# Graph attention: the maxima of a group's visits kept in PSUM instead of SBUF

## The chip, the cores and the metric

The kernel runs on one core of a Trainium2 chip. The metric is the device time of one execution in microseconds, the median of several runs. The engines are named as in the profile: PE (matrix products), PEld (its weight loads), DVE (vector), ACT (scalar), POOL (GpSimd) and SP (which issues transfers). SBUF is the large on-chip memory that all of these read; PSUM is the small one that PE writes its products to, in eight banks of 512 four-byte columns per partition, and that DVE and ACT can read and write. POOL cannot reach it.

## The reference

Two layers of a graph network run over 12,500 nodes of 64 features and 212,500 edges. Layer 0 sends typed messages along the edges, adds them per node and applies a gated update. Layer 1, where the change lies, is attention over the edges of each source node. Cut to that:

```python
feat = jnp.concatenate([x[src], edge_weights, x[dst]], axis=1)
h = jax.nn.relu(feat @ W_att1.T + b_att1)
scores = (h @ W_att2.T + b_att2)[:, 0]
m = jax.ops.segment_max(scores, src, num_segments=num_nodes)
e = jnp.exp(scores - m[src])
denom = jax.ops.segment_sum(e, src, num_segments=num_nodes)
alpha = e / denom[src]
msg = jax.ops.segment_sum(alpha[:, None] * lin_x[dst], src, num_segments=num_nodes)
```

The segment maximum is what the changed lines compute a part of.

## The kernel before

The kernel first normalizes the nodes, sorts the edges and builds tables; then it adds up layer 0's messages, updates the nodes, writes for every edge a row (its part of the attention's hidden layer and the node's features) to DRAM in the order of the source nodes, and then runs the attention stage, from about 4950 us to 7010 us. A last stage applies the gated update of layer 1.

The attention stage works on *visits*. Nodes lie in windows of 128, edges in tiles of 128, and a visit is one tile seen from one window. Four visits are a group (`GV`), and the function `tick` of each engine handles one group in each of its stages: 444 ticks, in a hardware loop whose body writes out six of them (`CS`), 74 bodies. In one tick an engine works on up to seven different groups, one per stage, and the groups' buffers rotate over six slots. The order of the instructions on each engine is the order in which `tick` names them. Engines wait for one another by semaphores alone (`after_c`), and DVE waits for its own earlier results by a semaphore too (`ch.do` marks an instruction, `ch.need` waits for it).

The order on DVE in one tick, with the lines of the profile:

- L1981 makes the mask of stage 0 (512 columns). It waits for POOL's L847, which subtracts the window's base from the edges' source numbers.
- L1966, four times in a tick and spread over its first half, adds one visit's sums to the running sums `acc`: one stream from `acc` in SBUF, one from PSUM bank 6 or 7, and the one-column factor `C_cr` from SBUF. Each waits for the one before.
- L1994, after the first of them, adds up three parts of a maximum from PSUM bank 5, columns 0 to 11, where PE's L1378 has written them.
- L2001, after the second, reduces PSUM bank 4 (four visits of 128 columns) to four maxima, `C_tm`.
- L2011, after the third, runs the scan of the running maximum: each new maximum is the larger of the visit's own (`C_tm`) and the one before it plus a penalty (`C_pen`, large and negative where a new window begins). Its start value is the last column of the scan before, from `C_mn`. It waits for L2001's mark.
- The fourth L1966 follows, then L1975 twice and L1970 four times, which score the edges of the visits of stage 1. L1970 reads two streams from SBUF. After the third tick of a body L2032 copies one column.

POOL, in one tick: L847 and L849 for stage 0; L855 to L862, which split a score into three parts; L867 and L869, the exponent's argument; L872, which multiplies the rows by the weights, 260 columns, both streams from SBUF, after ACT's L1081 has made the weights; L880 to L889, which split the scan's result into three parts for PE and wait for the scan. Then L847 of the next tick. PE's L1378 of the next tick waits for L889.

The scan and what leads to it, in `tick` of DVE:

```python
m_tm = ch.do(v.tensor_reduce(C_tm[:, t3, :], four(bank[4], P), AX.X, ALU.max))
...
ch.need(m_tm)
after_c(dve, c_pen, t3, j3)
after_c(dve, c_new, t3, j3, 1)
after_c(dve, c_mn, t3, j3, CS - 1)
v.tensor_tensor_scan(C_mn[:, 1 + k:1 + k + GV], C_pen[:, t3, :], C_tm[:, t3, :], C_mn[:, k:k + 1],
                     ALU.add, ALU.max).then_inc(c_new, 1)
```

Of the kernel before, what the change touches and what calls it, by code (L numbers as in the profile page):

```python
# [5 lines left out]
P = 128  # L6
# [19 lines left out]
GV = 4  # L26
# [4 lines left out]
CS = 6  # L31
# [103 lines left out]
def build(nc, x, src, dst, attr, etype, edge_matrix, w_ih0, w_hh0, b_ih0, b_hh0,  # L135
          w_att1, b_att1, w_att2, b_att2, w_lin, b_lin, w_ih1, b_ih1, w_hh1, b_hh1, out):
    f32, i32, bf16, u16 = mybir.dt.float32, mybir.dt.int32, mybir.dt.bfloat16, mybir.dt.uint16
    ALU = mybir.AluOpType
    ACT = mybir.ActivationFunctionType
    AX = mybir.AxisListType  # L140
# [16 lines left out]
    def regs(engine, tab, v, top, n=GV):  # L157

        _, r = nc.values_load_multi_w_load_instructions(
            tab[0:1, ds(v, n)], engines=(engine,), min_val=0, max_val=top,  # L160
            skip_runtime_bounds_check_because="the table's entries are bounded when it is made")
        return r

    def per_group(t, a):

        return t.unsqueeze(2).to_broadcast([P, GV, a])

    with ctx:
# [80 lines left out]
        def part(t, n, limit):  # L249
            at[0] += n  # L250
            assert at[0] <= limit, at[0]
            return t[:, at[0] - n:at[0]]
# [42 lines left out]
        def marks(n=NS):  # L295
            return part(ring, n * GV, RING).rearrange("p (s u) -> p s u", s=n)
# [39 lines left out]
        C_parts = part(ring, CS * PARTS * GV // 2, RING).bitcast(bf16).rearrange("p (s k) -> p s k", s=CS)  # L336
        C_kl = part(ring, CS * GV // 2, RING).bitcast(bf16).rearrange("p (s u) -> p s u", s=CS)
        C_mp = part(ring, CS * GV * PARTS // 2, RING).bitcast(bf16).rearrange("p (s u k) -> p s u k", s=CS, u=GV)
        C_raw, C_s, C_r, C_tm, C_pen, C_mo, C_mr, C_df, C_cr, C_mg, C_z, C_d, C_p = (marks(CS) for _ in range(13))
        C_zero, C_step = part(ring, GV, RING), part(ring, GV, RING)  # L340
        C_mn = part(ring, 1 + CS * GV, RING)
        at[0] = 0
# [28 lines left out]
        bank = [banks[:, j * BANK:(j + 1) * BANK] for j in range(8)]  # L371

        bank_b = [b.bitcast(bf16) for b in bank]

        def four(b, k):
            return b[:, 0:4 * k].rearrange("p (u k) -> p u k", u=4)
# [4 lines left out]
        def two(b, k):  # L381
            return b[:, 0:2 * k].rearrange("p (u k) -> p u k", u=2)
# [149 lines left out]
        def after_c(eng, s, t, j, back=0, incs=1):  # L532

            after(eng, s, t, j, back, CS, incs)
# [916 lines left out]
        def _(dve):  # L1451
            v = nc.vector
            ch = Chain(dve, own["dve"])
# [382 lines left out]
            def of_group(g):  # L1836
                w = slice(g * n, (g + 1) * n)
                return (w,) + tuple(small[:, j * NW + w.start:j * NW + w.stop] for j in range(3))
# [33 lines left out]
            for k in range(G_SLOTS):  # L1872
# [35 lines left out]
                if 0 <= g < N_GROUPS and rest == 0:  # L1908
                    w, _, std, _ = of_group(g)
# [53 lines left out]
            def tick(i, s, stages):  # L1963
                def add_sums(u):
                    k = acc[:, ds(r[u], 1), :].rearrange("p a k -> p (a k)")
                    return v.scalar_tensor_tensor(k, k, C_cr[:, t6, u:u + 1], bank[6 + t6 % 2][:, u * (HID + 1):(u + 1) * (HID + 1)],  # L1966
                                                  ALU.mult, ALU.add)

                def score(u):
                    v.scalar_tensor_tensor(C_V[:, t1, u, 0:H1], C_V[:, t1, u, 0:H1], 0.0, w2bc[:, :], ALU.max, ALU.mult,  # L1970
                                           accum_out=C_raw[:, t1, u:u + 1]).then_inc(c_raw, 1)

                def add_parts(half):
                    c = slice(2 * half, 2 * half + 2)
                    v.tensor_tensor(C_V[:, t1, c, 0:H1], two(bank[2 + half], H1), C_V[:, t1, c, 0:H1], ALU.add).then_inc(c_add, 1)  # L1975

                if 0 in stages:
                    after_c(dve, c_kl, s, i)
                    after_c(dve, c_MKt, s, i, CS)
                    after_c(dve, c_S, s, i, CS)  # L1980
                    v.tensor_tensor(C_N[:, s, :, :], iota_b[:, :].unsqueeze(1).to_broadcast([P, GV, P]),  # L1981
                                    per_group(C_kl[:, s, :], P), ALU.not_equal).then_inc(c_N, 1)
                if 6 in stages:
                    t6, j6 = stages[6]
                    r = regs(ENG.DVE, wwin, j6 * C_BODY + t6 * GV, N_WIN - 1)
                    after_c(dve, c_ag, t6, j6)
                    after_c(dve, c_cr, t6, j6)
                    after_c(dve, c_acc, t6, j6, 1)
                    m_acc = ch.do(add_sums(0))
                if 4 in stages:  # L1990
                    t4, j4 = stages[4]
                    after_c(dve, c_mm, t4, j4)
                    after_c(dve, c_d, t4, j4, CS)
                    v.tensor_reduce(C_mg[:, t4, :], bank[5][:, 0:GV * PARTS].rearrange("p (u k) -> p u k", k=PARTS), AX.X, ALU.add).then_inc(c_mg, 1)  # L1994
                if 6 in stages:
                    ch.need(m_acc)
                    m_acc = ch.do(add_sums(1))
                if 3 in stages:
                    t3, j3 = stages[3]
                    after_c(dve, c_MKt, t3, j3)  # L2000
                    m_tm = ch.do(v.tensor_reduce(C_tm[:, t3, :], four(bank[4], P), AX.X, ALU.max))  # L2001
                if 6 in stages:
                    ch.need(m_acc)
                    m_acc = ch.do(add_sums(2))
                if 3 in stages:
                    k = t3 * GV
                    ch.need(m_tm)
                    after_c(dve, c_pen, t3, j3)
                    after_c(dve, c_new, t3, j3, 1)
                    after_c(dve, c_mn, t3, j3, CS - 1)  # L2010
                    v.tensor_tensor_scan(C_mn[:, 1 + k:1 + k + GV], C_pen[:, t3, :], C_tm[:, t3, :], C_mn[:, k:k + 1],  # L2011
                                         ALU.add, ALU.max).then_inc(c_new, 1)
                if 6 in stages:
                    ch.need(m_acc)
                    add_sums(3).then_inc(c_acc, 1)
                if 1 in stages:
                    t1, j1 = stages[1]
                    after_c(dve, c_s, t1, j1, CS, incs=2)
                    dve.wait_ge(c_pre, (j1 * CS + t1) * 2 + 1)
                    add_parts(0)  # L2020
                    dve.wait_ge(c_pre, (j1 * CS + t1) * 2 + 2)
                    add_parts(1)
                    dve.wait_ge(c_add, (j1 * CS + t1) * 2 + 1)
                    score(0)
                    score(1)
                    dve.wait_ge(c_add, (j1 * CS + t1) * 2 + 2)
                    score(2)
                    score(3)
                if 3 in stages and t3 == CS - 1:
                    after_c(dve, c_new, t3, j3)  # L2030
                    after_c(dve, c_df, t3, j3, 1)
                    ch.do(v.tensor_copy(C_mn[:, 0:1], C_mn[:, CS * GV:1 + CS * GV]))  # L2032
            run_ticks(dve, tick, 7, ch, CS * (3 + 1) + 1, CS, C_LOOPS)


# [54 lines left out]
```

## Time and profile before

| what | value |
|---|---|
| median of 3 runs | 7132.49 us (7132.23 to 7132.98) |
| span of the profiled execution | 7126.2 us |
| busy: PE, PEld, DVE, ACT, POOL | 4969.5, 3750.6, 4617.6, 1960.1, 5093.4 us |
| instructions | 172629 |
| granted PE clock, mean over the span | 0.709 of full speed |
| attention stage | about 4950 to 7010 us |

The span runs from the first to the last instruction of the one execution that was profiled; the runs' times are those of whole executions without the profiler. Busy time is the union of an engine's instructions, so an engine that waits is not busy. The mean busy share of an engine over the span mixes stages with different limits; the attention stage has its own table below.

### The profile page before, as it was taken

What the parts mean: (1) busy time and instruction counts of PE and PEld (TensorE: products, weight loads), DVE (VectorE), ACT (ScalarE), POOL (GpSimd) and SP (SyncE); (2) the same over time, 40 slices, a digit from 0 to 9 for tenths busy, and PEclk for the clock granted to TensorE, in tenths of its full rate; (3) what the DMA queues carried; (4) which work ended last, traced back from release to release, by engine and by line L of the source; (5) the groups of instructions that cost most, each with busy time, mean ns of one, the idle gap of its engine ahead of it and who ended that gap; (6) DMA issues with size and microseconds to landing.
All of it is one profiled execution on the core that took longest, in us unless ns stands there. A gap on an engine that the chain in (4) does not pass through costs nothing.

```text
span 7126.2 us, 172629 instructions
## 1 busy us (share of the span) xinstructions
PE 4969.5 (70%) x30025; PEld 3750.6 (53%) x30026; DVE 4617.6 (65%) x20346; ACT 1960.1 (28%) x5229; POOL 5093.4 (71%) x10449
## 2 busy tenths in 40 slices
PE   6444666666643766666666666665888888888887
PEld 2333444444543544444444444444777777777775
DVE  5777888888643743333333333334999999999997
ACT  4000000000000432222222222222455555545555
POOL 1677777777777367777777777776777777777775
PEclk9555555555555777777777777777888888888888
DMA  8233333333432143333333333333333333333333
GB/s 270 59 59 56 57 55 57 55 57 55 76 59 51 55 128 112 106 108 105 102 101 102 103 102 102 102 102 126 93 94 94 92 94 92 94 92 94 92 94 93
DMA packets 1146494, 649.15 MB, mean 91 GB/s; under 512 B 798449, under 2 KB 1050339, under 8 KB 1145572
## 3 DMA queue, kind: packets, MB, share of 16 engines
q1 hardware_dynamic: 1006804, 412.21, 23.6%
q0 software_dynamic: 137728, 233.30, 11.4%
q10 hardware_dynamic: 1888, 2.83, 0.2%
q8 instruction: 25, 0.41, 0.0%
q14 instruction: 49, 0.40, 0.0%
HBM read 360.75 MB, written 311.42 MB: 94 GB/s over the span
## 4 chain that ended last, share of the span: by engine, by line
issue 18%; PE 15%; POOL 14%; DVE 6%; DMA 4%; ACT 3%; POOLq 1%; DVEq 1%; ACTq 0%; SPq 0%
PE banks L1357 8%; POOL rows_by_src L827 5%; DMA rows_by_src<-ring 3%; PE banks L1403 2%; DVE wide L1970 1%; ACT ring L1052 1%; ACT ring L1045 1%; PE banks L1358 1%; POOL ring L872 1%; DVE wide L1975 1%; POOL ring L888 1%; PE banks L1418 1%; DVE ring L1927 1%; PE banks L1345 1%; POOL ring L869 1%
## 5 line engine op out<-in xcount | busy, mean ns | idle before, releaser
L827 POOL DMA_INDIRECT rows_by_src<-ring x1760 | 1781.8, 1012 | 552.0 <-issue 474.2
L799 POOL DMA_INDIRECT wide<-msg_table,ring x1664 | 1650.2, 992 | 634.9 <-issue 459.8
L1357 PE MATMUL banks<-wide,ring 128*128 x3520 | 1304.5, 499 | 492.7 <-ACT ring L1045 381.3
L1271 PE MATMUL banks<-wide,ring 128*128 x3520 | 860.7, 427 | 524.1 <-DMA wide<-msg_table,ring 319.9
L1357 PEld LDWEIGHTS banks<-wide,ring 128*128 128x128 f32 x3520 | 758.3, 267 | 767.7 <-issue 721.3
L1271 PEld LDWEIGHTS banks<-wide,ring 128*128 128x128 f32 x3520 | 784.9, 329 | 603.3 <-issue 602.8
L1938 DVE COPY ring<-ring 128x4 f32<-128x4 f32 x440 | 80.5, 183 | 1225.2 <-DMA rows_by_src<-ring 1224.9
L1052 ACT COPY ring<-banks 128x416 f32<-128x416 f32 x880 | 402.3, 509 | 1479.2 <-PE banks L1358 1479.2
L1723 DVE TENSOR_TENSOR acc<-acc,banks 128x64 f32 x1760 | 389.5, 221 | 510.2 <-PE banks L1271 298.5
L1403 PE MATMUL banks<-wide,ring 128*128 x5328 | 719.3, 268 | 0.0
L1403 PEld LDWEIGHTS banks<-wide,ring 128*128 128x128 bf16 x5328 | 552.7, 111 | 109.2
L1418 PE MATMUL banks<-ring 128*128 128x65 f32 x3552 | 571.6, 312 | 2.6
L987 ACT COPY ring<-wide 128x32 int32 (+1 forms) x52 | 11.0, 218 | 1956.8 <-DMA wide<-msg_table,ring 1954.4
L1966 DVE SCALAR_TENSOR_TENSOR acc<-acc,ring,banks 128x65 f32 x1776 | 494.8, 279 | 81.3 <-issue 3.9
L1418 PEld LDWEIGHTS banks<-ring 128*128 128x128 f32 x3552 | 508.8, 221 | 44.0 <-POOL ring L872 0.3
L1927 DVE TENSOR_TENSOR ring<-iota_b,kl_all 128x512 bf16<-128x512 bf16 x440 | 305.4, 694 | 303.6 <-issue 271.7
L1358 PE MATMUL banks<-wpair,ring 128*128 128x144 bf16 x1760 | 494.2, 281 | 0.0
L1970 DVE SCALAR_TENSOR_TENSOR wide<-wide,w2bc 128x144 f32<-128x144 f32 x1776 | 450.0, 308 | 0.0
L1345 PE MATMUL banks<-ident_b,ring 128*128 128x128 bf16 x1760 | 213.9, 258 | 307.8 <-DVE ring L1927 306.2
L1245 PE MATMUL banks<-ring,tri_b 128*128 128x400 bf16 x416 | 208.0, 515 | 314.1 <-DVE ring L1728 314.1
L872 POOL TENSOR_TENSOR ring<-wide,ring 128x260 f32<-128x260 f32 x444 | 281.0, 633 | 153.7 <-ACT ring L1081 153.7
L1073 ACT ACTIVATE ring<-ring,ones 128x512 f32<-128x512 bf16 x444 | 320.4, 722 | 205.2 <-DVE ring L1981 195.8
(324 smaller groups left out, 9819.8 us busy)
## 6 DMA issues: line engine op xcount, KB each, us to landing
wide<-rows_by_src SPq DMA_DIRECT2D x1776, 105.0 KB, 2.0
ring<-attr_turned SPq DMA_DIRECT2D x440, 128.0 KB
attr_turned<-ring SPq DMA_DIRECT2D x416, 96.0 KB, 2.1
rows_by_src<-ring POOLq DMA_INDIRECT x1760
wide<-msg_table,ring POOLq DMA_INDIRECT x1664
ring<-attr_by_dst SPq DMA_DIRECT2D x208, 64.0 KB
attr_turned<-ring SPq DMA_DIRECT2D x208, 64.0 KB
attr_by_dst<-in_edge_attr_dram SPq DMA_DIRECT2D x1, 13281.2 KB
```

Source lines behind the costliest of these rows:

```text
L799: g.indirect_dma_start(out=A_g[:, b * GV + u, :], out_offset=None, in_=table[:, :], in_offset=bass.IndirectOffsetOnAxis(ap=A_idx[:, b * GV ...
L827: g.indirect_dma_start(out=rows_d[:, :], out_offset=bass.IndirectOffsetOnAxis(ap=B_pos[:, s, u:u + 1], axis=0), in_=B_row[:, s, u, :], in_ ...
L1052: a.copy(B_row[:, t, 2 * half:2 * half + 2, 0:ROW_ONE], two(bank[2 + 2 * (t % 2) + half], ROW_ONE)).then_inc(b_row, 1)
L1271: last = mm(bank[s][:, u * HID:(u + 1) * HID], A_D[:, s, u, :], A_g[:, ds(r[u], 1), :].rearrange("p a k -> p (a k)"), start=True, stop=True)
L1357: mm(b, B_DT[:, t, u, :], qh[:, w, :].rearrange("p a k -> p (a k)"), start=True, stop=False)
L1358: last = mm(b[:, 0:H1], B_at[:, t, ds(o[u], 1), :].rearrange("p a k -> p (a k)"), wpair[:, :], start=False, stop=True)
L1403: last = mm(b, C_STb[:, t1, u, :], w[:, k * H1:(k + 1) * H1], start=k == 0, stop=k == PARTS - 1)
L1418: last = mm(bank[6 + t % 2][:, u * (HID + 1):(u + 1) * (HID + 1)], C_S[:, t, u, :], C_W[:, t % 2, u, :], start=True, stop=True)
L1723: v.tensor_tensor(t, t, bank[s][:, u * HID:(u + 1) * HID], ALU.add).then_inc(a_acc, 1)
L1927: v.tensor_tensor(B_D[:, s, :, :], iota_b[:, :].unsqueeze(1).to_broadcast([P, GV, P]), per_group(kl, P), ALU.is_equal).then_inc(b_D, 1)
L1966: return v.scalar_tensor_tensor(k, k, C_cr[:, t6, u:u + 1], bank[6 + t6 % 2][:, u * (HID + 1):(u + 1) * (HID + 1)], ALU.mult, ALU.add)
L1970: v.scalar_tensor_tensor(C_V[:, t1, u, 0:H1], C_V[:, t1, u, 0:H1], 0.0, w2bc[:, :], ALU.max, ALU.mult, accum_out=C_raw[:, t1, u:u + 1]).th ...
```

## The change

The four maxima of a group are written to columns 16 to 19 of PSUM bank 5, and the scan reads them there. There is one such buffer in place of six slots in SBUF; the SBUF buffers that were allocated behind it move by 96 bytes. The instructions, their order and their waits are the same on every engine.

```diff
-        C_raw, C_s, C_r, C_tm, C_pen, C_mo, C_mr, C_df, C_cr, C_mg, C_z, C_d, C_p = (marks(CS) for _ in range(13))
+        C_raw, C_s, C_r, C_pen, C_mo, C_mr, C_df, C_cr, C_mg, C_z, C_d, C_p = (marks(CS) for _ in range(12))
...
+        C_tm = bank[5][:, 4 * GV:5 * GV]
...
-                    m_tm = ch.do(v.tensor_reduce(C_tm[:, t3, :], four(bank[4], P), AX.X, ALU.max))
+                    m_tm = ch.do(v.tensor_reduce(C_tm, four(bank[4], P), AX.X, ALU.max))
...
-                    v.tensor_tensor_scan(C_mn[:, 1 + k:1 + k + GV], C_pen[:, t3, :], C_tm[:, t3, :], C_mn[:, k:k + 1],
+                    v.tensor_tensor_scan(C_mn[:, 1 + k:1 + k + GV], C_pen[:, t3, :], C_tm, C_mn[:, k:k + 1],
                                          ALU.add, ALU.max).then_inc(c_new, 1)
```

## Rows read from the trace of the kernel before

**Rows 1.** The page, part 1: span, and each engine's busy us and instructions.

```profile
span 7126.2 us, 172629 instructions
PE 4969.5 (70%) x30025; PEld 3750.6 (53%) x30026; DVE 4617.6 (65%) x20346; ACT 1960.1 (28%) x5229; POOL 5093.4 (71%) x10449
```

**Rows 2.** Table by stretches: start:end and length, each engine's busy us, clock, DMA.

```profile
5600.00:6000.00 400.00, 348.28 (x3210) 286.54 (x3210) 370.26 (x1574) 202.08 (x608) 287.70 (x1299) 0.86 0.37 94
```

**Rows 3.** Groups, DVE, 5400 to 6900 us: busy us, mean ns | idle before, releaser.

```profile
L1981 DVE TENSOR_TENSOR ring<-iota_b,ring 128x512 bf16<-128x512 bf16 x325 | 223.4, 687 | 52.1 <-POOL ring L847 50.9
```

**Rows 4.** Groups, DVE, whole run (`small`, `nt`, `ring` in SBUF, `banks` PSUM).

```profile
L2011 DVE TENSOR_TENSOR_SCAN ring<-ring 128x4 f32<-128x4 f32 x444 | 130.2, 293 | 0.1
...
L1592 DVE TENSOR_TENSOR nt<-small 100x1 f32<-100x1 f32 x2 | 0.3, 158 | 0.1
...
L1594 DVE TENSOR_TENSOR small<-nt,banks 100x1 f32<-100x1 f32 x2 | 0.3, 156 | 1.0 <-PE banks L1200 1.0
```

**Rows 5.** Single lines, 4950 to 7010 us: duration ns minimum/median/maximum.

```profile
L2011 DVE TENSOR_TENSOR_SCAN ring<-ring x444: 218/222/676, 4956.7 to 7001.3; 128x4 f32<-128x4 f32 x148
...
L1966 DVE SCALAR_TENSOR_TENSOR acc<-acc,ring,banks x1776: 264/281/286, 4968.8 to 7008.3; 128x65 f32 x198
```

**Rows 6.** Timeline, DVE, first and second tick: start us, us, operation, [idle before].

```profile
5300.54 0.69 DVE L1981 TENSOR_TENSOR ring<-iota_b,ring 128x512 bf16<-128x512 bf16 x1 [0.24 <-POOL ring L847]
...
5302.83 0.23 DVE L2011 TENSOR_TENSOR_SCAN ring<-ring 128x4 f32<-128x4 f32 x1
5303.05 0.28 DVE L1966 SCALAR_TENSOR_TENSOR acc<-acc,ring,banks 128x65 f32 x1
...
5304.98 0.08 DVE L1970 DVE_READ_ACCUMULATOR wide<-wide,w2bc 128x1 f32 x1
5305.07 0.69 DVE L1981 TENSOR_TENSOR ring<-iota_b,ring 128x512 bf16<-128x512 bf16 x1
...
5307.34 0.22 DVE L2011 TENSOR_TENSOR_SCAN ring<-ring 128x4 f32<-128x4 f32 x1
5307.58 0.28 DVE L1966 SCALAR_TENSOR_TENSOR acc<-acc,ring,banks 128x65 f32 x1
```

**Rows 7.** Timeline, POOL, the same three ticks.

```profile
5302.91 0.63 POOL L872 TENSOR_TENSOR ring<-wide,ring 128x260 f32<-128x260 f32 x1 [0.40 <-ACT ring L1081]
5303.51 0.20 POOL L880 TENSOR_TENSOR ring<-ring 128x4 bf16<-128x4 f32 x1
...
5304.66 0.22 POOL L847 TENSOR_TENSOR ring<-wide,wbase 128x4 bf16<-128x4 f32 x1
...
5307.39 0.66 POOL L872 TENSOR_TENSOR ring<-wide,ring 128x260 f32<-128x260 f32 x1 [0.40 <-ACT ring L1081]
...
5311.87 0.62 POOL L872 TENSOR_TENSOR ring<-wide,ring 128x260 f32<-128x260 f32 x1 [0.32 <-ACT ring L1081]
5312.59 0.20 POOL L880 TENSOR_TENSOR ring<-ring 128x4 bf16<-128x4 f32 x1
...
5313.73 0.20 POOL L847 TENSOR_TENSOR ring<-wide,wbase 128x4 bf16<-128x4 f32 x1
```

**Rows 8.** Timeline, DVE, the third tick of that loop body.

```profile
5309.64 0.69 DVE L1981 TENSOR_TENSOR ring<-iota_b,ring 128x512 bf16<-128x512 bf16 x1
...
5311.91 0.60 DVE L2011 TENSOR_TENSOR_SCAN ring<-ring 128x4 f32<-128x4 f32 x1
5312.44 0.27 DVE L1966 SCALAR_TENSOR_TENSOR acc<-acc,ring,banks 128x65 f32 x1
...
5314.27 0.08 DVE L1970 DVE_READ_ACCUMULATOR wide<-wide,w2bc 128x1 f32 x1
...
5314.34 0.67 DVE L1981 TENSOR_TENSOR ring<-iota_b,ring 128x512 bf16<-128x512 bf16 x1
```

**Rows 9.** Timeline, ACT, the first and the third tick.

```profile
5302.55 0.20 ACT L1081 ACTIVATE ring<-ring 128x4 f32<-128x4 f32 x1 [0.38 <-POOL ring L869]
...
5311.58 0.20 ACT L1081 ACTIVATE ring<-ring 128x4 f32<-128x4 f32 x1 [0.32 <-POOL ring L869]
```

## The prediction, made before the changed kernel was run

> **What bounds the kernel now.** I read the page first, to see that no engine is full: POOL and PE are busy for 71% and 70% of the span, DVE for 65% [rows 1]. The change touches the attention stage alone, so next I took the table by stretches. In 400 us of that stage DVE is busy for 370 us, PE for 348 us and POOL for 288 us [rows 2]. DVE is what to look at, but 30 us of idle time are left on it.
>
> The groups of DVE instructions in 1500 us of the stage say where that idle time lies: 52.1 us stand before L1981, the first instruction of a tick, and 50.9 us of these end when POOL's L847 ends [rows 3]. So the tick is set in turn by two loops: by DVE's own instructions, and by POOL's sequence, which leads through L872 and L880 to L889 and then to L847 of the next tick. A gain on DVE is a gain in time only in the ticks in which DVE ends last.
>
> The groups of the whole run give the scan L2011 130.2 us for 444 instructions, 293 ns for four elements [rows 4], and the line by itself gives 218 ns at least, 222 ns in the median and 676 ns at most [rows 5]. So most scans are alike and a few are much longer. The timeline shows both kinds in one body of the loop.
>
> In the tick that begins at 5300.54 the scan starts at 5302.83, takes 0.23 us, and the next accumulation L1966 starts 0.22 us after it; in the tick after that it takes 0.22 us and L1966 comes after 0.24 us [rows 6]. POOL's L872 starts only after the scan, at 5302.91 and at 5307.39 [rows 7].
>
> In the third tick, which begins at 5309.64, L872 starts at 5311.87, just ahead of the scan [rows 7], and runs for 0.62 us. The scan starts at 5311.91, takes 0.60 us, and the next L1966 comes at 5312.44, 0.53 us after the scan's start [rows 8]. The scan ends 0.02 us after L872.
>
> I read this as one engine holding up the other. The scan's two streams, C_pen and C_tm, both lie in SBUF, and so does what L872 reads. L1966 reads one stream from SBUF, one from PSUM and a one-column scalar from SBUF, and runs next to L872 in every tick: 1776 of them lie between 264 and 286 ns [rows 5]. That form is never held. The changed scan has exactly that form: C_pen from SBUF, C_tm from PSUM, the one-column start value from SBUF.
>
> **The change part by part.** The change removes no instruction, adds none and moves none; every wait stays, on all engines and queues. Two operands change place.
>
> How often a scan is held: all scans take 130.2 us, and at the median they would take 444 x 0.222 = 98.6 us, so 31.6 us are holding. One hold is 0.60 - 0.22 = 0.38 us, which makes 83 of them. There are 74 loop bodies of six ticks, so this is one per body, in the third tick in the rows shown, and about nine strays. On DVE a hold delays the next instruction by 0.53 - 0.23 = 0.30 us (0.23 is the mean of the two free ticks): 83 x 0.30 = 24.9 us at most.
>
> *Third tick.* It lasts 5314.34 - 5309.64 = 4.70 us, and DVE ends last in it: L1981 follows the last score's read with no gap [rows 8]. What it lasts without the hold I take from the first tick, whose scan stands at the same place (2.29 us after L1981, here 2.27). There the last score's read ends at 5305.06, 2.01 us after the L1966 that follows the scan [rows 6]. In the third tick that L1966 would start 0.23 us after the scan, at 5312.14. The last read would end at 5314.15 instead of 5314.35, and L1981 keeps its place beside it, so it starts at some 5314.15 instead of 5314.34. That is 0.19 us, less than the 0.30, because from that L1966 to the last read the held tick takes only 1.91 us. POOL does not take the place: L880 is held with the scan today (it starts 0.10 us after L872's end, in the first tick 0.03 us before it [rows 7]), so L847, which ends at 5313.93, will end some 0.13 us earlier; L1981 needs that end and about 0.19 us (5304.66 + 0.22 to 5305.07 [rows 6, 7]), and 5313.80 + 0.19 = 5313.99 is still before 5314.15. So 74 x 0.19 = **14.1 us**.
>
> *First and second tick.* Here the scan comes first, and L872 pays. After ACT's L1081 ends, L872 starts 0.09 us later in the third tick (5311.78 to 5311.87) and 0.16 us later in the first (5302.75 to 5302.91) [rows 7, 9]; the second tick's L872 also shows the longer wait, 0.40 us against 0.32, and takes 0.66 us instead of 0.62 [rows 7]. So L872 would start 0.07 to 0.08 us earlier. POOL ends last in the first tick: L1981 comes 0.19 us after L847 and 0.01 us after the end of the last read, whereas DVE's own instructions follow each other 0.07 us before the recorded end of the one ahead (5312.44 against 5311.91 + 0.60 [rows 8]). So DVE has 0.08 us to give there. At best both ticks give 0.08 us, with 0.03 us more in the second: 74 x 0.19 = 14.1 us. At worst they give nothing, if POOL's last instructions then meet the four score instructions L1970, which read two streams of SBUF like the scan, and wait for those instead. I take a good third, **5 us**.
>
> *Strays.* Nine holds elsewhere, at up to 0.30 us, some of them in ticks that POOL ends: **2 us**.
>
> *The write to PSUM and the read from it.* No row of the trace shows DVE writing PSUM. For the read there are rows: in the visit table one-element instructions take 158 ns with both operands in SBUF and 156 ns with one in PSUM [rows 4]. So the read costs nothing. For the write the bounds are zero and a whole small instruction once more, 0.16 us; I take zero, since the two memories differ by 2 ns where both can be read off. A faster write would bring nothing, because a small cost is covered here: the next L1966 starts 0.07 us before the end of a held scan, so a scan of 0.22 us would let it start after 0.15 us, and it starts after 0.22 to 0.24. Some 0.08 us per tick are free on DVE. Past that every 0.01 us per tick costs up to 4.4 us. Behind the scan on DVE stand the last L1966 and the scores. POOL's L880 waits for the scan, but in the first tick it starts 0.45 us after the scan's end, behind L872.
>
> Against that read price stands the Trainium skill, Perfetto Trace Analysis, section Optimizing Scalar/DVE Operations: about 60 ns of data access per instruction on SBUF and about 125 ns on PSUM. By that rule scan and reduction would each take 65 ns longer, an estimate of 0.13 us per tick from that page; past the cover that is 0.05 x 444 = 22 us, and the sum would be nothing. The trace's 156 against 158 ns disagrees for the read; for the write no run here shows it.
>
> *Bank 5.* PE's L1378 writes columns 0 to 11 of that bank and L1994 reads them. L1378 waits for the end of POOL's split of the maxima, which comes after the scan, and L1994 stands ahead of the reduction on DVE. So the new user of the bank meets nobody. The buffer shrinks from six slots to one, but DVE alone writes and reads it, in order.
>
> Sum: 14.1 + 5 + 2 = 21 us, 0.29%. The profiled execution spans 7126.2 us; the median of the runs is 7132.49, 6.3 us more, which lies outside the span and is not touched. 7132.5 - 21 = 7111.5 us.
>
> **The rivals.**
> 1. *POOL swallows it.* DVE ends the third tick earlier, but the fourth tick then waits for POOL, or POOL's last instructions shift into the scores. For it: 50.9 us of waits for L847, so POOL is close everywhere. Against it: in the third tick L880 is released as well. If half the third tick's gain and all of the others' goes, 7 us are left: 7125 us. Within 0.2%.
> 2. *The hold stays*, because C_pen and the start value still come from SBUF. For it: two SBUF operands remain. Against it: L1966 has the same two and is never held [rows 5]. Price 0: 7132 us.
> 3. *PSUM is slow for DVE*, the rival on the other side. Place: between the reduction's end and the next L1966. It costs from 0.08 us per tick on, and makes the kernel slower by 0.2% from 0.08 + (21 + 14) / 444 = 0.16 us on, just the upper bound of the write. If the write and the read both cost that bound, 0.32 us, then 0.24 x 444 = 107 us are lost and 21 gained: 7218 us. For it: no row shows the write. Against it: the read costs nothing measurable. The rule of the Perfetto Trace Analysis page, above, would put it at 7133 us.
>
> **How the numbers follow.** Two measurements of this kernel can be told apart from about 0.2%, 14.3 us, so "faster" means below 7118.2. The forecast (a gain of 14 to 37 us) gets 0.73, rival 1 0.14, rival 2 0.04, rival 3 up to 0.16 us 0.05 and beyond 0.04. Faster 0.73, same 0.23, slower 0.04. The low end is all of the holding (24.9 us) with most of the first two ticks: 36 us, 7096. The high end takes in rival 1: 7125. What is outside are rivals 2 and 3, 0.13 together, and a few hundredths of more gain.
>
> **What the profile of the changed kernel would show.** The scan's row: a maximum below 0.3 us and a mean at the median, at 0.22 to 0.25 us. L872 never more than 0.63 us, and 0.09 us after L1081 in every tick. The reduction near 684 ns. The stage shorter by about 20 us, the other stages as before. The idle time before L1981 that POOL's L847 ends stays or grows. The prediction is wrong if scans of 0.6 us are still there (rival 2), if reduction or scan last over 0.1 us longer (rival 3), or if the long scans are gone and the stage is as long as before with more waiting for L847 (rival 1).

## The result, and the profile after

| what | before | changed |
|---|---|---|
| median of 12 runs each | 7131.17 us (7127.31 to 7133.60) | 7113.68 us (7106.06 to 7121.03) |
| ratio | | 0.9977, interval 0.9969 to 0.9985 |
| span of the profiled execution | 7126.2 us | 7112.4 us |

The changed kernel is faster by 17.5 us, 0.23%; the interval allows 11 to 22 us. The prediction was a gain of 21 us and a time of 7111.5 us. Behind L372 every line number of the changed kernel is larger by two: L2011 is now L2013, L872 is L874, L1981 is L1983, L847 is L849.

The page shows how little an edit of this size moves the shares. First the page's part 1 of the changed kernel, to be held against [rows 1]:

```profile
span 7112.4 us, 172629 instructions
PE 4955.1 (70%) x30025; PEld 3733.9 (52%) x30026; DVE 4604.4 (65%) x20346; ACT 1961.1 (28%) x5229; POOL 5093.4 (72%) x10449
```

POOL has the same busy time to a tenth of a microsecond; DVE has lost 13.2 us of it. In the stretch of [rows 2], from 5600 to 6000 us, the engines now get through a little more: PE 3232 instructions in place of 3210, DVE 1588 in place of 1574, at the same granted clock of 0.86.

```profile
5600.00:6000.00 400.00, 350.26 (x3232) 289.35 (x3231) 371.03 (x1588) 202.70 (x609) 288.87 (x1311) 0.86 0.37 94
```

Where the busy time of DVE went is told by single lines, from 4950 to 6987 us (duration in ns as minimum/median/maximum, then the first and the last start):

```profile
L2013 DVE TENSOR_TENSOR_SCAN ring<-ring,banks x444: 214/218/225, 4957.2 to 6986.9; 128x4 f32<-128x4 f32 x148
...
L2003 DVE TENSOR_REDUCE banks<-banks x444: 690/693/700, 4956.5 to 6986.1; 128x4 f32<-128x512 f32 x148
```

The longest scan takes 225 ns, where it was 676 [rows 5]: no scan is held any more. The median is 4 ns lower. The first scan starts at 4957.2 us, before at 4956.7, and the last at 6986.9, before at 7001.3 [rows 5]. So the attention stage is 14.9 us shorter, and the rest of the program did not give any of it. The reduction, which now writes to PSUM, takes 693 ns in the median. Before, at L2001, it took 683:

```profile
L2001 DVE TENSOR_REDUCE ring<-banks x444: 682/683/692, 4956.0 to 7000.5; 128x4 f32<-128x512 f32 x148
```

POOL's L872, now L874, is the other side of the hold. Its longest instance took 678 ns and now takes 626 (4950 to 7010 us before, to 6987 us after):

```profile
L872 POOL TENSOR_TENSOR ring<-wide,ring x444: 622/624/678, 4961.9 to 7004.2; 128x260 f32<-128x260 f32 x148
L874 POOL TENSOR_TENSOR ring<-wide,ring x443: 622/623/626, 4962.4 to 6986.4; 128x260 f32<-128x260 f32 x148
```

The groups of DVE, 5400 to 6900 us (busy us, mean ns | idle time before them, and what ended most of it), answer to [rows 3]:

```profile
L2003 DVE TENSOR_REDUCE banks<-banks 128x4 f32<-128x512 f32 x327 | 226.7, 693 | 1.3
L1983 DVE TENSOR_TENSOR ring<-iota_b,ring 128x512 bf16<-128x512 bf16 x326 | 224.8, 690 | 47.4 <-POOL ring L849 44.8
...
L2013 DVE TENSOR_TENSOR_SCAN ring<-ring,banks 128x4 f32<-128x4 f32 x327 | 71.4, 218 | 0.0
```

The idle time before the first instruction of a tick went down from 52.1 to 47.4 us. The prediction expected it to stay or to grow.

Now a third tick of a loop body, DVE's timeline first (start us, us, operation):

```profile
5307.37 0.69 DVE L1983 TENSOR_TENSOR ring<-iota_b,ring 128x512 bf16<-128x512 bf16 x1
...
5309.65 0.22 DVE L2013 TENSOR_TENSOR_SCAN ring<-ring,banks 128x4 f32<-128x4 f32 x1
5309.89 0.28 DVE L1968 SCALAR_TENSOR_TENSOR acc<-acc,ring,banks 128x65 f32 x1
...
5311.77 0.14 DVE L2034 COPY ring<-ring 128x1 f32<-128x1 f32 x1
5311.86 0.69 DVE L1983 TENSOR_TENSOR ring<-iota_b,ring 128x512 bf16<-128x512 bf16 x1
```

POOL's timeline, the first and the third tick of the same body:

```profile
5300.64 0.62 POOL L874 TENSOR_TENSOR ring<-wide,ring 128x260 f32<-128x260 f32 x1 [0.40 <-ACT ring L1083]
...
5309.62 0.62 POOL L874 TENSOR_TENSOR ring<-wide,ring 128x260 f32<-128x260 f32 x1 [0.32 <-ACT ring L1083]
```

And ACT's, for the same two ticks:

```profile
5300.27 0.20 ACT L1083 ACTIVATE ring<-ring 128x4 f32<-128x4 f32 x1 [0.39 <-POOL ring L871]
...
5309.33 0.20 ACT L1083 ACTIVATE ring<-ring 128x4 f32<-128x4 f32 x1 [0.34 <-POOL ring L871]
```

L874 still starts just ahead of the scan, at 5309.62 against 5309.65, as it did before [rows 7, 8]. But the scan takes 0.22 us beside it and not 0.60, the next accumulation comes 0.24 us after the scan's start and not 0.53, and the tick lasts 5311.86 - 5307.37 = 4.49 us where it lasted 4.70. In the first tick L874 starts 5300.64 - 5300.47 = 0.17 us after L1083's end; in the third 0.09 us. That difference was there before, and it has not gone.

The same over the whole loop: the time from one mask (L1981, now L1983) to the next, for each of the six ticks of a body, worked out from the records of the 71 whole bodies from the third on, in ns (the long scans are counted over all 444):

| tick of the body | 1 | 2 | 3 | 4 | 5 | 6 | mean body |
|---|---|---|---|---|---|---|---|
| before, median | 4527 | 4583 | 4697 | 4500 | 4341 | 4994 | |
| changed, median | 4537 | 4574 | 4515 | 4502 | 4342 | 4995 | |
| before, mean | 4528 | 4614 | 4709 | 4516 | 4378 | 4989 | 27735 |
| changed, mean | 4543 | 4616 | 4539 | 4511 | 4378 | 4946 | 27533 |
| long scans before | 0 | 1 | 72 | 0 | 6 | 4 | 83 in all |
| long scans after | 0 | 0 | 0 | 0 | 0 | 0 | none |

A body is 0.201 us shorter in the mean, and 74 bodies make 14.9 us. The third tick gives 0.170 us of it by the means, 0.182 by the medians. The sixth tick gives 0.043 us of mean although its median has not moved: in 22 of the 71 bodies it now lasts less than 4.88 us, which it did in none before. Why was not pursued. The first tick takes 0.015 us back, and the others give nearly nothing.

### The profile page after: what moved, and what is told of

Its sections match the earlier page's. It is cut to its first block, busy times and chain, and to the rows that moved or that the text cites. A ratio compares the mean times of both kernels' runs of the same rounds, so it can differ in the third digit from the quotient of the medians.

```text
span 7112.4 us, 172629 instructions
## 1 busy us (share of the span) xinstructions
PE 4955.1 (70%) x30025; PEld 3733.9 (52%) x30026; DVE 4604.4 (65%) x20346; ACT 1961.1 (28%) x5229; POOL 5093.4 (72%) x10449
## 4 chain that ended last, share of the span: by engine, by line
issue 19%; POOL 17%; PE 14%; DVE 5%; DMA 4%; ACT 3%; POOLq 2%; DVEq 1%; ACTq 0%; SPq 0%
PE banks L1359 8%; POOL rows_by_src L829 6%; DMA rows_by_src<-ring 3%; ACT ring L1054 1%; PE banks L1405 1%; POOL ring L890 1%; PE banks L1360 1%; POOL ring L874 1%; POOL ring L871 1%; ACT ring L1047 1%; POOL ring L869 1%; POOL ring L882 1%; POOL ring L863 1%; DVE wide L1972 1%; DVE ring L1929 1%
## 5 line engine op out<-in xcount | busy, mean ns | idle before, releaser
L1972 DVE SCALAR_TENSOR_TENSOR wide<-wide,w2bc 128x144 f32<-128x144 f32 x1776 | 450.9, 309 | 0.0
L874 POOL TENSOR_TENSOR ring<-wide,ring 128x260 f32<-128x260 f32 x444 | 276.7, 623 | 153.8 <-ACT ring L1083 153.8
L1977 DVE TENSOR_TENSOR wide<-banks,wide 128x288 f32<-128x288 f32 x888 | 371.5, 454 | 8.8 <-PE banks L1405 5.4
```

## The experiments

The theory of the prediction, A below, is that the scan is held by POOL's L872 because it reads two streams from SBUF, and that the read from PSUM alone brings the gain. Against it stood B, that it is the write of the maxima to PSUM that counts; C, that it is neither, but the six slots that became one and the buffers that moved by 96 bytes; and, for the delay of L872 in the first two ticks, D, that POOL's own sequencer makes it by the order of its waits, and E, that the scan, which comes first there, makes it. Each kernel was timed in five rounds against the kernel before on the same chip. The median of the kernel before was 7126.21 us beside the first four experiments, 7125.35 beside the next four and 7121.53 beside the last two.

### The read alone

```diff
+        C_px = bank[5][:, 4 * GV:5 * GV]
...
+            v.memset(C_px, 0.0).then_inc(c_init, 1)
...
-                    v.tensor_tensor_scan(C_mn[:, 1 + k:1 + k + GV], C_pen[:, t3, :], C_tm[:, t3, :], C_mn[:, k:k + 1],
+                    v.tensor_tensor_scan(C_mn[:, 1 + k:1 + k + GV], C_pen[:, t3, :], C_px, C_mn[:, k:k + 1],
```

> Leaves out the tie between the two: the reduction writes its maxima to SBUF as before, and the scan reads a PSUM buffer that was set to zero once. So the read alone is changed. Theory A (a scan with two streams from SBUF and POOL's L872 hold each other): no scan over 0.3 us, the reduction at 683 ns as before, and the time of the changed kernel, ratio 0.9977 (0.997 to 0.9985). Rival B (the gain comes from the write, a shorter way from reduction to scan): scans of 0.6 us are still there, ratio 1.000.

Measured: 7106.48 us, ratio 0.9971 (0.9960 to 0.9982). The scan and the reduction in single lines, 4950 to 6980 us:

```profile
L2014 DVE TENSOR_TENSOR_SCAN ring<-ring,banks x444: 214/217/225, 4955.2 to 6979.1; 128x4 f32<-128x4 f32 x148
...
L2004 DVE TENSOR_REDUCE ring<-banks x444: 682/683/693, 4954.5 to 6978.3; 128x4 f32<-128x512 f32 x148
```

No scan is long, although the reduction still writes to SBUF, with its 683 ns. The whole gain is there without the write. A body takes 27444 ns here, 89 less than in the changed kernel; but the intervals of the two ratios overlap, and each body comes from one execution, so a small cost of the write beside this read is neither shown nor excluded.

### The write alone

```diff
+            v.memset(C_tm, 0.0).then_inc(c_init, 1)
...
-                    m_tm = ch.do(v.tensor_reduce(C_tm[:, t3, :], four(bank[4], P), AX.X, ALU.max))
+                    m_tm = ch.do(v.tensor_reduce(C_px, four(bank[4], P), AX.X, ALU.max))
```

> The other half: the reduction writes PSUM, and the scan reads an SBUF buffer that was set to zero once. Theory A: about 83 scans of 0.6 us as before, the reduction near 693 ns as in the changed kernel, ratio 1.000 (0.9992 to 1.0008). Rival B: few or no long scans, ratio 0.998.

Measured: 7126.43 us, ratio 1.0002 (0.9993 to 1.0011), with 80 long scans. Single lines, 4950 to 7001 us:

```profile
L2014 DVE TENSOR_TENSOR_SCAN ring<-ring x444: 218/222/673, 4956.4 to 6999.7; 128x4 f32<-128x4 f32 x148
...
L2004 DVE TENSOR_REDUCE banks<-banks x444: 690/692/700, 4955.7 to 6998.9; 128x4 f32<-128x512 f32 x148
```

B falls. The write to PSUM adds 9 ns to the reduction's row and nothing that the time shows.

### One slot, in SBUF

```diff
-        C_zero, C_step = part(ring, GV, RING), part(ring, GV, RING)
+        C_zero, C_step, C_tm = (part(ring, GV, RING) for _ in range(3))
```

The reduction and the scan use this one buffer of four columns. The buffers behind the old place move by 96 bytes as in the changed kernel, `C_mn` alone by 80.

> One buffer of four columns in SBUF instead of six slots, at another place in the ring; no PSUM. Theory A: 80 to 90 long scans, ratio 1.000 (0.9992 to 1.0008). Rival C (the gain comes from one buffer in place of six, or from the 96 bytes by which the buffers behind it moved): ratio 0.998.

Measured: 7127.25 us, ratio 1.0000 (0.9991 to 1.0009), 84 long scans; the single line, 4950 to 7001 us:

```profile
L2012 DVE TENSOR_TENSOR_SCAN ring<-ring x444: 218/222/675, 4955.2 to 7000.1; 128x4 f32<-128x4 f32 x148
```

C falls: neither the number of slots nor the moved addresses matter.

### The two waits ahead of L872, exchanged

```diff
-                    after_c(pool, c_p, t, j)
                     after_c(pool, c_ag, t, j, 2)
+                    after_c(pool, c_p, t, j)
```

`c_p` is the wait for ACT's weights, `c_ag` the wait for PE's sums of an earlier group (L1418), which free the buffer L872 writes to.

> The kernel before, with two waits ahead of POOL's L872 exchanged: first the one for PE's sums of an earlier group, then the one for ACT's weights. In the first two ticks of a body a register instruction of POOL's sequencer stands between the end of ACT's L1081 and L872; with the exchange it is done before the weights come. Theory D (that instruction is the 0.08 us by which L872 starts later in these ticks): L872 starts 0.09 us after L1081 ends in all ticks, so it comes ahead of the scan in the first two ticks as well; with theory A that makes some 230 long scans instead of 83, and each of these ticks grows from 4.53 or 4.57 to some 4.70 us: 74 x 0.3 = 22 us slower, ratio 1.003 (1.001 to 1.004). Rival E, my own step in the prediction (the scan that came first holds L872): L872 starts as late as before in these ticks, 83 long scans, ratio 1.000.

Measured: 7127.17 us, ratio 1.0001 (0.9992 to 1.0010). L872 came 147 ns after L1081 in all six ticks, which neither theory had expected; D wanted 82 ns. Instead of taking the delay out of two ticks, the exchange brought it into the other four. The trace's records of POOL's sequencer say why: here the wait for the weights is an instruction of its own in every tick, with another one between it and L872. In the kernel before that is so in the first two ticks alone: in the first, at 5302.75 us, the wait's record starts 0.03 us after L1081's end, another sequencer instruction 0.10 us after that, and L872 a further 0.03 us later. In ticks three to six L872 carries the wait itself. With L872 later, 47 scans were long in place of 83, the group's mean 266 ns in place of 293 [rows 4], and the time did not move: in the mean the third tick became 16 ns shorter and the sixth 52 ns longer. This decided nothing between D and E, so a cleaner form followed.

### The wait for the buffer put early, without the change

```diff
+                    after_c(pool, c_ag, t, j, 2)
                     after_c(pool, c_mg, t, j)
...
                     after_c(pool, c_p, t, j)
-                    after_c(pool, c_ag, t, j, 2)
```

The wait for the buffer stands at the head of the stage, ahead of L867, and only the weights' wait is left before L872.

> The kernel before, with POOL's wait for PE's sums of an earlier group taken from L872 to the head of its stage, ahead of L867, so that L872 itself waits for ACT's weights and for nothing else. Theory D (the 0.16 us between the end of L1081 and L872 in the first two ticks is POOL's sequencer, which takes the wait for the weights in an instruction of its own and one more behind it): L872 starts 0.08 to 0.09 us after L1081 in all six ticks. With theory A it is then ahead of the scan in the first two ticks as well: more than 150 long scans, and 5 to 25 us slower, ratio 1.0007 to 1.0035. Theory E (the scan that came first holds L872): no change in the first two ticks, 83 long scans, ratio 1.000.

Measured: 7124.43 us, ratio 1.0000 (0.9991 to 1.0009). L872 came 82 ns after L1081 in all six ticks: D holds, and E, by which the scan makes the delay, falls. The rest of the expectation, more holds and a slower kernel, was only half right. The scans of the first three ticks of a body from DVE's timeline, and L872 of the same ticks from POOL's:

```profile
5299.97 0.23 DVE L2011 TENSOR_TENSOR_SCAN ring<-ring 128x4 f32<-128x4 f32 x1
...
5304.46 0.65 DVE L2011 TENSOR_TENSOR_SCAN ring<-ring 128x4 f32<-128x4 f32 x1
...
5309.00 0.22 DVE L2011 TENSOR_TENSOR_SCAN ring<-ring 128x4 f32<-128x4 f32 x1
```

```profile
5300.07 0.62 POOL L872 TENSOR_TENSOR ring<-wide,ring 128x260 f32<-128x260 f32 x1 [0.32 <-ACT ring L1081]
...
5304.47 0.62 POOL L872 TENSOR_TENSOR ring<-wide,ring 128x260 f32<-128x260 f32 x1 [0.32 <-ACT ring L1081]
5309.20 0.62 POOL L872 TENSOR_TENSOR ring<-wide,ring 128x260 f32<-128x260 f32 x1 [0.32 <-ACT ring L1081]
```

Where the scan starts 0.10 or 0.20 us ahead it is free; where the two start together, at 5304.46 and 5304.47, it is held. The second tick's scan is now held in all 72 bodies that were counted, and the third is mostly free (8 held), since L872 comes later there. In all 109 scans are long, and a body takes 27720 ns, some 15 less than before. The hold moved, and so a kernel that reads both streams from SBUF gains nothing from the earlier L872.

### The same move in the changed kernel

> The same move of a wait in the changed kernel. Theory D with A: L872 0.08 to 0.09 us after L1081 in all ticks, no long scan, and POOL's chain 0.08 us shorter in the first two ticks: between nothing and 74 x 0.16 = 12 us less than the changed kernel, ratio 0.996 to 0.9977. Theory E: as the changed kernel, 0.9977.

Measured: 7100.98 us, ratio 0.9967 (0.9955 to 0.9980). Single line, 4950 to 6970 us, and then a first tick from POOL's and from ACT's timeline:

```profile
L2013 DVE TENSOR_TENSOR_SCAN ring<-ring,banks x444: 214/217/225, 4952.8 to 6969.7; 128x4 f32<-128x4 f32 x148
```

```profile
5295.15 0.62 POOL L874 TENSOR_TENSOR ring<-wide,ring 128x260 f32<-128x260 f32 x1 [0.32 <-ACT ring L1083]
```

```profile
5294.86 0.21 ACT L1083 ACTIVATE ring<-ring 128x4 f32<-128x4 f32 x1 [0.47 <-POOL ring L872]
```

L874 comes 5295.15 - 5295.07 = 0.08 us after L1083's end, where it was 0.17; the median is 82 ns in all six ticks, and no scan is held. In the profiled execution a body takes 27343 ns, 190 less than in the changed kernel. But the six run times fall into two groups, three from 7096.65 to 7097.07 us and three from 7104.89 to 7106.65, and the profile is of the shortest. The interval of the ratio overlaps the changed kernel's. So the step of 0.1% points the way that was expected, and is not shown.

### The next pair of streams: the score weights in PSUM

L1970, now L1972, four times in a tick, reads two streams from SBUF as the old scan did. In the changed kernel its longest takes 405 ns at a median of 304 (4950 to 6987 us):

```profile
L1972 DVE SCALAR_TENSOR_TENSOR wide<-wide,w2bc x1776: 295/304/405, 4950.8 to 6980.7; 128x144 f32<-128x144 f32 x198
```

Its second stream is a constant row of 144 columns, which fits into the free part of PSUM bank 2 (the added wait of PE stands only in the ticks behind the loop, which start no new group):

```diff
+        w2_p = bank[2][:, 2 * H1:3 * H1]
...
+                    if 0 not in stages:
+                        after_c(pe, c_raw, t1, j1, 1, incs=GV)
...
+            v.tensor_copy(w2_p, w2bc[:, :]).then_inc(c_init, 1)
...
-                    v.scalar_tensor_tensor(C_V[:, t1, u, 0:H1], C_V[:, t1, u, 0:H1], 0.0, w2bc[:, :], ALU.max, ALU.mult,
+                    v.scalar_tensor_tensor(C_V[:, t1, u, 0:H1], C_V[:, t1, u, 0:H1], 0.0, w2_p, ALU.max, ALU.mult,
```

> The changed kernel, and the row of weights that the four score instructions read as their second stream copied once into 144 free columns of PSUM bank 2, so that they too read one stream from SBUF and one from PSUM. Theory A says that they hold POOL's small instructions L888 and L889 today, as L872 held the scan (0.36 us from one to the next instead of 0.15): these then follow each other after 0.15 us, POOL's chain is 0.2 to 0.3 us shorter in every tick, and the ticks that POOL ends fall to what DVE needs: 74 x 0.3 to 0.5 us, ratio 0.991 to 0.995. A rival: POOL's instructions are slow there for another reason, ratio 0.9977.

Measured: 7064.33 us, ratio 0.9913 (0.9899 to 0.9927). Two of POOL's short instructions run beside the scores. In the changed kernel, 4950 to 6987 us:

```profile
L890 POOL TENSOR_TENSOR ring<-ring x443: 200/282/359, 4958.1 to 6984.4; 128x4 bf16<-128x4 f32 x148
L891 POOL TENSOR_TENSOR ring<-ring x443: 204/207/381, 4958.4 to 6984.7; 128x4 bf16<-128x4 f32 x148
```

And here, 4950 to 6940 us, with the scores' own line:

```profile
L891 POOL TENSOR_TENSOR ring<-ring x444: 201/207/214, 4956.2 to 6938.1; 128x4 bf16<-128x4 f32 x148
L892 POOL TENSOR_TENSOR ring<-ring x444: 204/205/208, 4956.5 to 6938.4; 128x4 bf16<-128x4 f32 x148
...
L1976 DVE SCALAR_TENSOR_TENSOR wide<-wide,banks x1772: 292/299/303, 4953.1 to 6931.0; 128x144 f32<-128x144 f32 x197
```

L890's median falls from 282 to 207 ns and both instructions' maxima to 214 and below; the scores' maximum falls from 405 to 303 ns. So the hold went in both directions, and it ends on both engines when one stream of the DVE instruction leaves SBUF. Two more of POOL's short instructions, L849 and L851 of stage 0 in the changed kernel, fall with them: their medians go from 228 to 198 and from 272 to 199 ns. A body takes 26898 ns, 636 less than in the changed kernel, which is 47.0 us over 74 bodies.

### Two additions that bring nothing more

With the mask's constant operand in PSUM as well (bank 3, four-byte columns in place of two-byte ones in SBUF):

> The kernel with the weights in PSUM, and the row of 128 column numbers that L1981 compares with put into PSUM bank 3 as well (four bytes instead of two), so that no DVE instruction of the stage reads two streams from SBUF. Theory A: POOL's L855, L861 and L862 no longer wait at the end of L1981; another 0 to 0.1 us per tick where POOL ends last, ratio 0.990 to 0.995. A rival: L1981 gets slower by the wider stream, its row over 0.70 us, and the ratio is above that of the kernel with the weights alone.

Measured: 7065.35 us, ratio 0.9914 (0.9901 to 0.9928). The mask's group, 5400 to 6900 us, reads

```profile
L1989 DVE TENSOR_TENSOR ring<-banks,ring 128x512 bf16<-128x512 f32 x335 | 230.6, 688 | 34.4 <-POOL ring L851 31.4
```

It takes 688 ns as against 690 in the changed kernel, so DVE had nothing to win. POOL had. Its instruction L858 in the kernel with the weights alone, L859 here, is the one that starts while the mask runs. First with the weights alone, 4950 to 6940 us, then with the mask's operand in PSUM too:

```profile
L858 POOL TENSOR_TENSOR ring<-ring x444: 198/200/570, 4950.6 to 6931.9; 128x4 f32<-128x4 f32 x148
...
L859 POOL TENSOR_TENSOR ring<-ring x444: 198/199/202, 4950.2 to 6933.9; 128x4 f32<-128x4 f32 x148
```

With the weights alone 83 of these were held, each until 0.06 us after the mask's end: all that started up to 0.49 us after the mask's start. Of those that started 0.51 us after it or later, none took more than 0.25 us. Here none is. Theory A holds for this third pair as well. What it was to bring, up to 0.1 us per tick, is not there: a body takes 26912 ns, with the weights alone 26898. So nothing waited for what POOL won at this place.

With the buffer's wait put early as well:

> The changed kernel with the weights of the scores in PSUM and POOL's wait moved ahead of L867, both of which made the kernel faster alone (0.9913 and 0.9967). Theory D: L872 0.08 us after L1081 in all ticks. In the first two ticks of the kernel with the weights in PSUM POOL still ends last, so some of the 2 x 0.08 us per body comes on top: ratio 0.9895 to 0.9915. If DVE alone is left as the bound: 0.9913 again.

Measured: 7063.53 us, ratio 0.9915 (0.9902 to 0.9929), the same as without it. The six ticks' medians differ from those without it by at most 6 ns, so an earlier L872 is not what a tick waits for here.

### The score weights in PSUM, without the change

> The kernel before with the weights of the scores in PSUM and the maxima in SBUF as before: what the change is worth where POOL's chain is shorter. Theory A: the scan keeps two streams from SBUF, so L872 still holds it in some ticks (20 to 200 long scans, depending on which of the two comes first in the new rhythm), and most of a hold counts, as DVE now ends more ticks: 0.2 to 0.3 us for each, so slower than the changed kernel with the same weights (0.9913): ratio 0.992 to 0.996. If the long scans are gone with the weights in PSUM, 0.9913.

Measured: 7077.59 us, ratio 0.9936 (0.9923 to 0.9950). The scan's group over the whole run:

```profile
L2016 DVE TENSOR_TENSOR_SCAN ring<-ring 128x4 f32<-128x4 f32 x444 | 124.9, 281 | 0.1
```

72 scans are long, 39 of them in the third tick and 33 in the others. A body takes 27082 ns, with the change 26898: 0.185 us, 13.7 us over 74 bodies. By the profiles the change keeps its worth when the other hold is gone; the intervals of the two ratios, 0.9923 to 0.9950 and 0.9899 to 0.9927, just touch. The simplest of the fastest kernels of this study is the one with the maxima and the weights in PSUM, 0.9913; the two additions measured the same.

## Why the prediction was right, and which step was not

*The hold, right.* That the scan is held because both its streams lie in SBUF was read from rows that only stood beside each other; the read alone, the write alone and the single slot in SBUF now show it. The comparison with L1966 carried: one stream from SBUF, one from PSUM and a one-column factor is a form that L872 does not hold, 225 ns at most for the scan. The Trainium skill says so too: SBUF — State Buffer, section Who interferes with whom, has a DVE instruction with two SBUF inputs contend with a GpSimd instruction that reads SBUF, and one with at most one SBUF input, outside certain fast modes, not. The 676 ns before and the 225 ns after agree. That section does not say whether a one-column start value counts as an input; these rows say that it does not.

*The third tick, right.* It was put at 0.19 us per body. It became 0.170 us shorter in the mean and 0.182 in the median: 12.6 or 13.5 us in place of 14.1.

*The strays, not shown.* Eleven long scans lay outside the third tick, where nine were put. The held fifth ticks lasted 4.61 us against a median of 4.34, the held sixth ticks 5.05 us against 4.99, so by an estimate from these rows they cost 6 x 0.27 + 4 x 0.05 = 1.8 us, near the 2 us of the prediction. But the fifth tick is not shorter in the mean, and what the sixth gives, 0.043 us or 3.2 us over 74 bodies, comes from its 22 short instances. That the other ticks together give about 2 us, as was put, is luck.

*First and second tick, wrong.* The prediction read L872's later start there (0.16 us after L1081 and not 0.09) as the scan's doing and took 5 us for it. Their medians became 0.010 us longer and 0.009 us shorter and their means 0.015 and 0.002 us longer, so the term is nothing. L874 still starts 0.16 to 0.17 us after L1083 in them. The experiments with the wait put early show that the order of the waits on POOL makes this delay, since moving one wait takes it to 82 ns with the scan in either form. The rows that misled agreed with both readings: of the three ticks shown, the scan came first in the two in which the wait is a separate instruction. The fifth tick of the same trace spoke against it: there the scan came first too and ran free in 66 of 74 bodies, and L872 started 82 ns after L1081 all the same. What the scan did to L872 lies in L872's length and is small: its median went from 627 to 622 ns in the first tick, from 640 to 623 in the second and from 671 to 623 in the fifth. So "the scan comes first, and L872 pays" was right, but the price was at most 0.05 us, and the ticks did not get shorter by it.

*Write and read of PSUM, right that they cost next to nothing.* The prediction took zero, with up to 0.08 us per tick hidden. The reduction became 10 ns longer and the scan 4 ns shorter, and the write alone measured 1.0002. The estimate of 65 ns each that the prediction drew from the Trainium skill, Perfetto Trace Analysis, section Optimizing Scalar/DVE Operations, is not borne out by these two rows. Rival 3 fell, and rival 2 fell with the last long scan.

*The sum.* Without the wrong term the predicted 21 us are 16; the loop's records give 14.9 us, the profiled spans 13.8 and the run times 17.5 (11 to 22). That 21 still lies in this interval is luck, since 5 us of it were not there. Rival 1, POOL taking half, with 7 us left, lies outside it and fell as well: the idle time before the mask went down by 4.7 us and did not grow. Why it went down rather than staying was not pursued.

## What to carry to other kernels

When a group's mean lies well above its median, look at the minimum and maximum of the line and find what ran beside the long ones: a DVE instruction that reads two streams from SBUF, however short, can be held for as long as POOL's instruction beside it, and the other way round. Moving one of the two streams to PSUM, a small intermediate or a constant row, ended that here each time, for three pairs. It made the kernel faster for two of them; for the third, the mask, the hold was gone and the time stayed. Before an engine's late start is put down to a neighbour, look whether its own sequencer stands between the semaphore and the instruction.

## What the runs showed that was not expected

- A wait that POOL's sequencer takes in an instruction of its own, with another one behind it, puts 0.15 to 0.16 us between the releaser's end and the instruction; a wait that the instruction carries itself puts 0.08 us there (162 and 82 ns in the same kernel and the same loop body, 147 with the two waits exchanged).
- Which of two instructions is held depends on some hundredths of a microsecond between their starts. In the kernel before, every scan that started less than 28 ns ahead of L872, or up to 0.21 us behind it, was held and ended 20 to 25 ns after L872 (80 scans); between 28 and 32 ns ahead three of 21 were; none of the 198 that led by more was. There L872 was the longer one: 672 ns in the median at a lead of 30 to 39 ns, 640 at 60 to 69, 627 at 80 to 89 and 622 at 90 to 99 (three rows). In the changed kernel 74 scans started behind L872 while it ran, and none was held.
- A hold that is avoided in one tick can come back in another: with the earlier wait it moved from the third tick to the second, 72 of 72, and the time stayed at 1.0000.
- A scan of four columns takes 4 ns less with one stream from PSUM (218 and not 222), and a reduction of 512 columns takes 10 ns more when its four results go to PSUM (693 and not 683).
